# Two transformer layers on one core: score and transpose banks of the second attention, the order around the first FFN's batch edges, and the loop on TensorE in the first attention

## The chip, the cores and the metric

The kernel runs on one core of a Trainium2 chip, as a program written out by hand for five engines: PE (TensorE; its weight loads are listed as PEld), DVE (VectorE), ACT (ScalarE), POOL (GpSimd) and SP (SyncE, which issues DMAs). Each engine runs its own list of instructions in order, and semaphores order them against each other. The metric is the device time of the whole program in microseconds (us).

## The reference, cut to what matters

Eight batches of 256 tokens with 256 channels go through two layers. Each layer is an attention and a feed-forward part, both with a modulated layer norm ahead and a gate behind.

```python
x = L0_attn_x                                        # (8, 256, 256)
h = _layernorm(x, axis=-1) * (1 + ca) + sa
x = x + ga * _L0_attn_ref(h, L0_attn_w_qkv, L0_attn_w_out)     # 16 heads of 128
h = _layernorm(x, axis=-1) * (1 + cb) + sb
x = x + gb * _L0_ffn_ref(h, L0_ffn_lut, L0_ffn_gate_idx, L0_ffn_up_idx, L0_ffn_down_idx)
...
h = _layernorm(x, axis=-1) * (1 + ca) + sa
x = x + ga * _L1_attn_ref(h, L1_attn_Wqkv, L1_attn_Wproj, ...) # 16 heads, two queries each
h = _layernorm(x, axis=-1) * (1 + cb) + sb
x = x + gb * _L1_ffn_ref(h, L1_ffn_gate_w, L1_ffn_w1, L1_ffn_w2)
```

The second attention is a differential one: for each head, two softmaxes over the same keys' positions, of two sets of queries and keys of dimension 8, and one is subtracted from the other before the values (dimension 16) are weighted.

```python
A1 = _causal_sdpa(q1, k1, v)
A2 = _causal_sdpa(q2, k2, v)
diff = A1 - lam * A2
rms = jnp.sqrt(jnp.mean(diff * diff, axis=-1, keepdims=True) + EPS)
diff = diff / rms
diff = (1.0 - LAMBDA_INIT) * diff
```

The first FFN is a SwiGLU with 688 inner channels and weights looked up in a table of 16 values; the second is a mixture of 8 experts, of which two count for each token.

## The kernel before, in words

Four stages follow each other: first attention (to about 652 us), first FFN (667 to 797), second attention (802 to 1125) and the experts (1150 to the end). In all, batches come one after another, numbered from 0 to 7 (B is 8), and each engine has its own program of a batch. Most matrix products are done in three terms: each operand is split into a high half (ACT copies it, rounded) and a low half (DVE subtracts), and PE's helper `three` (L1419) multiplies high by high, high by low and low by high. PSUM has eight banks, `bank[0]` to `bank[7]`; tr_ps is bank 6 and y_ps is bank 7.

**First attention.** A batch has 16 steps, one per head. At step i PE makes queries and keys of head i, scores of head i-1, transposes the probabilities of i-2, weights the values of i-3 and projects i-4; DVE takes the maximum (L1056), ACT the exp, DVE the rest. On PE, batch 0 is written out, batches 1 to 6 are a loop of three rounds with two batches each (`pe.Fori(1, B - 1, 2)`, L1535), and batch 7 is written out again. DVE has a loop of the same kind (L1125), ACT one with a round per batch (L767). The input of the next batch is prepared at steps 9 to 13.

**First FFN.** A batch has six chunks (FK is 6) of 128 inner channels; the last holds 48. For chunk k PE makes gate and up into bank k % 4, ACT the silu (L797), DVE the product (L1157) and its low half (L1163), and PE's `down` adds the product of weights and chunk to bank 7, two chunks later. Within the batch the next batch's input is prepared: POOL fetches it (`next_input`, L612) and makes the reciprocal deviation (`rstd_stage`, L494), DVE normalises it (L979), PE transposes it (`prep`, L1433), ACT scales it (L705), and DVE's `prep_low` makes the halves that PE multiplies with: a cast (L993), then a subtraction (L995), at the last chunk. PE starts a batch only when that subtraction is done (h_ok). The input lies in h for even batches and in h_work for odd ones. POOL also prepares later stages there: per batch a memset of 1,024 columns of the second attention's query buffers (L624) and a `job`, which splits 1,024 columns of weights into halves (two casts L576, two subtractions L577) and starts the load of a later piece.

**Second attention.** A batch has 16 steps again (`head_step`). At step i PE makes the scores of head i+1 (`score`, L1618 and, for the mask, L1623): first those of the second half of the tokens (t = 1, 256 keys), into one of banks 1, 3 and 0, then those of the first half (t = 0), into bank 2 or 5. "Second queries" in this document's words for the change are the queries of that second half of the tokens. SCORES_IN names the bank of each head; a head's scores wait until the exp of the head that had the bank before is done (e_exp). DVE takes the maxima (L1223), ACT the exp of the four pieces with their sums (L824), DVE the difference of the two softmaxes (L1243), which it makes two heads behind the exp. Three heads behind, PE transposes the difference in three blocks of 128 x 128 into bank 4 (L1637, it waits for e_diff of the head and for t_ok of the head before, the end of ACT's copy out of the bank), ACT copies them to SBUF (L833), and one head later PE weights the values (L1651 to L1654). In every step PE's order is scores, transposes, values, and then the rest: at step 0 the values' own projection, at step 4 the transposes of the next input, at steps 6 and 8 the narrow projections of queries and keys of the next batch, at step 10 the transposes of the batch before's output (ACT copies them, L845), at step 12 its output projection. Batch 0 and batch 7 are written out, batches 1 to 6 loop, one per round.

## Time and profile before

| | |
|---|---|
| time before, median of 3 runs | 1370.07 us (1369.93, 1370.07, 1372.97) |
| profiled execution: its own time | 1370.72 us |
| its span | 1369.2 us |
| mean granted clock of TensorE | 0.981 of full |
| PE busy | 1277.4 us, 93% of the span |
| PEld busy | 1220.5 us, 89% |
| DVE busy | 1060.2 us, 77% |
| ACT busy | 789.8 us, 58% |
| POOL busy | 412.0 us, 30% |
| chain that ended last, by engine | PE 68%, ACT 10%, DVE 10%, issue 6%, POOL 3%, DMA 2% |

The shares are means over the whole span. Each of the four stages has its own mix, so the rows further down are read by stage. "Issue" in the chain is time in which the engine waited for nothing that the profile shows. The mean of the granted clock hides some stretches of a few us, at starts of stages and behind pauses of PE, in which it is half.

### The profile page before, as it was taken

Reading aid. Unit: us, or ns where it says so; the run is one execution under the profiler, and the core shown is the slowest. Engines: PE = TensorE matmul, PEld = TensorE weight load, DVE = VectorE, ACT = ScalarE, POOL = GpSimd, SP = SyncE. Lnnn points to the kernel's source line nnn. Section 1 sums busy time; section 2 is a strip of 40 time slices with the busy share of each in tenths; the row PEclk is TensorE's granted clock in tenths of the full one; section 3 lists DMA queues with packets and bytes.
Section 4 is the critical chain, followed back from the end, with each engine's and each line's share of the span. In section 5 each row is a group of like instructions: output and inputs, shape, how many; then the busy total and the mean of one; then the engine's idle time right before and its main releaser. Section 6 shows DMA issues by size and latency. Waiting matters only on the chain.

```text
span 1369.2 us, 30270 instructions
## 1 busy us (share of the span) xinstructions
PE 1277.4 (93%) x10004; PEld 1220.5 (89%) x10004; DVE 1060.2 (77%) x2550; ACT 789.8 (58%) x2574; POOL 412.0 (30%) x325
## 2 busy tenths in 40 slices
PE   5999999999999999999799978989999987999998
PEld 5999999899998999999688867888888876999997
DVE  4778888688887878888656659999999984666665
ACT  4555555555555565555434448889899982333333
POOL 3433416051331606143344431333212223111211
PEclk9999999999999999999999979999999998999999
DMA  6510101000000100001332254444344400001101
GB/s 232 154 56 3 42 1 43 3 24 20 24 20 3 43 1 24 20 24 66 96 93 69 63 153 132 140 130 126 115 115 146 139 23 24 24 24 35 33 23 39
DMA packets 51252, 87.20 MB, mean 64 GB/s; under 512 B 4944, under 2 KB 25728, under 8 KB 51104
## 3 DMA queue, kind: packets, MB, share of 16 engines
q1 hardware_dynamic: 45552, 64.24, 15.6%
q0 software_dynamic: 5456, 21.61, 5.1%
q8 instruction: 63, 1.03, 0.3%
q14 instruction: 37, 0.30, 0.1%
q10 hardware_dynamic: 144, 0.02, 0.0%
HBM read 58.44 MB, written 30.02 MB: 65 GB/s over the span
## 4 chain that ended last, share of the span: by engine, by line
PE 68%; ACT 10%; DVE 10%; issue 6%; POOL 3%; DMA 2%; SPq 0%; DVEq 0%; ACTq 0%; POOLq 0%
PE bank L1419 58%; PE bank L1517 4%; ACT pt_f L824 3%; ACT work L824 3%; DVE nmax L1223 3%; ACT raw L833 1%; PE bank L1433 1%; PE bank L1410 1%; PE bank L1637 1%; DVE work L1243 1%; DMA v<-stack_rows 1%; PE bank L1715 1%; DVE spare L979 1%; DMA stack_rows<-qk 1%; ACT qk L784 1%
## 5 line engine op out<-in xcount | busy, mean ns | idle before, releaser
L539 POOL TENSOR_TENSOR raw<-raw 128x624 f32<-128x624 f32 x105 | 164.8, 1569 | 345.4 <-DVE raw L1074 341.6
L1419 PE MATMUL bank<-h,W 128*128 128x256 f32 x1728 | 241.5, 291 | 8.7 <-DVE h L995 6.8
L1419 PEld LDWEIGHTS bank<-h,W 128*128 128x128 f32 x1728 | 220.7, 195 | 9.7 <-issue 4.4
L740 ACT ACTIVATE ot<-bank 128x256 fp32r<-128x256 f32 x128 | 49.3, 385 | 199.3 <-PE bank L1419 199.3
L1419 PE MATMUL bank<-h_work,W 128*128 128x256 f32 x1032 | 142.5, 287 | 10.6 <-issue 6.6
L1223 DVE TENSOR_REDUCE nmax<-bank 128x2 f32<-128x256 f32 (+1 forms) x256 | 129.3, 547 | 13.3 <-PE bank L1623 13.3
L1419 PEld LDWEIGHTS bank<-h_work,W 128*128 128x128 f32 x1032 | 128.5, 190 | 11.9 <-issue 11.9
L745 ACT ACTIVATE bank<-bank,nmax 128x256 f32<-128x256 f32 x256 | 114.2, 446 | 16.4 <-DVE nmax L1056 15.2
L1419 PE MATMUL bank<-pt,W 128*128 128x256 f32 x816 | 120.2, 285 | 1.7 <-DVE pt L1351 0.7
L824 ACT ACTIVATE work<-bank,nmax 128x128 f32<-128x128 f32 (+1 forms) x256 | 106.8, 465 | 22.5 <-DVE nmax L1223 22.4
L1419 PE MATMUL bank<-qk 128*128 128x256 f32 x768 | 114.8, 286 | 4.6 <-DVE work L1081 4.5
L1419 PE MATMUL bank<-ot,W 128*128 128x256 f32 x768 | 114.8, 286 | 2.5 <-DVE ot L1061 2.5
L1419 PE MATMUL bank<-pt,v 128*128 128x256 f32 x768 | 115.5, 286 | 1.1 <-DVE pt L1091 1.0
L732 ACT ACTIVATE qk<-bank 128x512 fp32r<-128x512 f32 x128 | 76.6, 598 | 68.0 <-PE bank L1419 66.8
L871 ACT ACTIVATE work<-bank 128x256 f32<-128x256 f32 x88 | 33.8, 384 | 136.3 <-PE bank L1419 136.3
L824 ACT ACTIVATE pt_f<-bank,nmax 128x128 f32<-128x128 f32 (+1 forms) x256 | 106.0, 453 | 9.2 <-DVE nmax L1223 9.2
L1419 PEld LDWEIGHTS bank<-pt,W 128*128 128x128 f32 x816 | 106.3, 191 | 3.7 <-DVE pt L1163 2.4
L1419 PEld LDWEIGHTS bank<-qk 128*128 128x128 f32 x768 | 102.1, 193 | 5.6 <-issue 5.3
L1419 PEld LDWEIGHTS bank<-pt,v 128*128 128x128 f32 x768 | 101.2, 192 | 4.8 <-issue 2.3
L1419 PEld LDWEIGHTS bank<-ot,W 128*128 128x128 f32 x768 | 101.3, 192 | 3.4 <-DVE ot L1061 3.4
L494 POOL TENSOR_TENSOR rstd<-ve,mhalf 128x2 f32<-128x2 f32 x33 | 23.6, 715 | 266.3 <-DVE ve L965 266.2
L1050 DVE TENSOR_TENSOR qk<-bank,qk 128x512 fp32r<-128x512 f32 x128 | 87.4, 683 | 17.0 <-ACT qk L732 16.7
(193 smaller groups left out, 3082.5 us busy)
## 6 DMA issues: line engine op xcount, KB each, us to landing
stack_rows<-qk SPq DMA_DIRECT2D x64, 256.0 KB, 3.0
x_cur<-x_steps SPq DMA_DIRECT2D x32, 256.0 KB, 3.0
W<-stack_rows SPq DMA_DIRECT2D x16, 512.0 KB, 4.1
spare<-x_steps POOLq DMA_DIRECT2D x25, 256.0 KB, 3.2
raw<-wqkv SPq DMA_DIRECT2D x12, 512.0 KB, 4.5
x_steps<-xn SPq DMA_DIRECT2D x24, 256.0 KB, 2.2
v<-stack_rows SPq DMA_DIRECT2D x32, 128.0 KB, 4.2
W<-stack_rows SPq DMA_DIRECT2D x32, 128.0 KB, 4.5
```

The costliest lines, as they stand in the source:

```text
L494: nc.gpsimd.tensor_tensor(rstd[:, :], ve[:, :], mhalf[:, 0:TT], ALU.pow).then_inc(rstd_ok, 1)
L539: nc.gpsimd.tensor_tensor(decoded, decoded, entries(j), ALU.add).then_inc(pchain, 1)
L732: nc.scalar.activation(qk[:, i % 2, 0].rearrange("p m n -> p (m n)"), bank[i % 2][:, :], ACT.Copy).then_inc(qk_hi, 1)
L740: nc.scalar.activation(ot[:, n % 4, 0, :], bank[4][:, 0:T], ACT.Copy).then_inc(o_hi, 1)
L745: last = nc.scalar.activation(bank[2][:, t * T:(t + 1) * T], bank[2][:, t * T:(t + 1) * T], ACT.Exp, bias=nmax[:, n % 2, t:t + 1], accum_o ...
L784: nc.scalar.activation(qk[:, 0, x].rearrange("p m n -> p (m n)"), narrow_ps(x, first)[:, :], ACT.Copy).then_inc(c_hi, 1)
L824: last = nc.scalar.activation(pc(i)[:, m, t * P:t * P + keys], scores(i, t)[:, m * keys:(m + 1) * keys], ACT.Exp, bias=nmax1[:, i % 4, t, ...
L871: nc.scalar.activation(sg[:, k % 2, :], bank[k % 3][:, 0:T], ACT.Silu).then_inc(eg_silu, 1)
L1050: nc.vector.tensor_tensor(qk[:, i % 2, 1].rearrange("p m n -> p (m n)"), bank[i % 2][:, :], qk[:, i % 2, 0].rearrange("p m n -> p (m n)"). ...
L1223: last = nc.vector.tensor_reduce(nmax1[:, i % 4, t, :], scores(i, t)[:, 0:2 * keys].rearrange("p (m n) -> p m n", m=2), AX, ALU.max, negat ...
L1419: ins = nc.tensor.matmul(ps, w(j, wp), m(j, mp), start=(first and j == 0 and a == 0), stop=(last and j == n - 1 and a == 2), **kw)
L1517: last = nc.tensor.transpose(bank[3][:, k * T + q * P:k * T + (q + 1) * P], probs[:, n % 2, q, k * P:(k + 1) * P], ident[:, :])
```

## The change

1. First attention, PE: the loop is gone. Batches 1 to 6 are written out like 0 and 7. DVE and ACT keep their loops.
2. Second attention, scores: SCORES_IN becomes i % 2, so t = 1 goes into banks 1 and 3 alone, and a head's scores wait for the exp of the head two before, where it was three before in most cases.
3. Second attention, transposes: `turned(n)` gives bank 4 for even heads and bank 0 for odd ones. The transposes of head n wait for ACT's copy of head n-2 and no longer of n-1; ACT copies from the same bank.
4. First FFN, DVE: `prep_low` stands at chunk 4 and no longer at the last chunk (batches 0 to 6).
5. First FFN, PE: the transposes of the next input, at chunk 3, stand behind `down(b, 0)` and no longer ahead of it (batches 0 to 6).
6. First FFN, POOL: before its memset and its job, POOL waits for h_ok of the next batch, the end of `prep_low`'s subtraction. The eighth memset moves to batch 0, the last rstd to batch 6 behind that wait, and zero_ok is signalled in batch 6.

```diff
--- before.py
+++ after.py
@@ -28,7 +28,7 @@
 EK = EI // P
 NORM_AT, PREP_AT, NARROW_AT, OUT_AT, DIFF_AT = 0, 4, (6, 8), 4, 10
 LO_ROWS = ((2, 3), (1, 3))
-SCORES_IN = [i % 3 for i in range(H1 - 1)] + [1]
+SCORES_IN = [i % 2 for i in range(H1)]
 STEPS = 4 * B
 OFF = 8
 PIECE = 1024
@@ -186,7 +186,11 @@
 
         def scores(i, t):
 
-            return bank[(1, 3, 0)[SCORES_IN[i]] if t else (2, 5)[i % 2]]
+            return bank[(1, 3)[SCORES_IN[i]] if t else (2, 5)[i % 2]]
+
+        def turned(n):
+
+            return bank[(4, 0)[n % 2]]
 
         WVP = W[:, C0 + 8192:C0 + 10240].rearrange("p (l n) -> p l n", l=2)
         WV1 = WVP[:, :, 0:512].rearrange("p l (c n) -> p l c n", c=CC)
@@ -616,14 +620,19 @@
             for j in range(RING):
                 fetch(j)
             for b in range(B):
-                rstd_stage(B + b + 1)
                 if b < B - 1:
+                    rstd_stage(B + b + 1)
                     next_input(b + 1)
-                else:
-                    pool.wait_ge(xn_ok, at(xn_ok, 2 * B))
-                link(nc.gpsimd.memset(zeros[b].bitcast(F32), 0.0))
+                pool.wait_ge(h_ok, at(h_ok, B + b + 1))
+                if b == B - 2:
+                    rstd_stage(2 * B)
+                if b == 0:
+                    link(nc.gpsimd.memset(zeros[B - 1].bitcast(F32), 0.0))
+                if b < B - 1:
+                    link(nc.gpsimd.memset(zeros[b].bitcast(F32), 0.0))
+                if b == B - 2:
+                    pool.sem_inc(zero_ok, 1)
                 job(b)
-            pool.sem_inc(zero_ok, 1)
             pool.wait_ge(down_done, at(down_done, B - 1, FK - 1))
             def router(b):
 
@@ -830,7 +839,7 @@
                 if n >= 0 and cur or n < 0 and prev:
                     act.wait_ge(t_full, at(t_full, b, n))
                     act.wait_ge(av_done, at(av_done, b, n - 2))
-                    nc.scalar.activation(ptf[:, n % 2, :], bank[4][:, 0:384], ACT.Copy).then_inc(t_ok, 1)
+                    nc.scalar.activation(ptf[:, n % 2, :], turned(n)[:, 0:384], ACT.Copy).then_inc(t_ok, 1)
                 if i == 3 and cur:
                     act.wait_ge(v1_full, at(v1_full, b))
                     act.wait_ge(av_done, at(av_done, b - 1, H1 - 1))
@@ -1149,7 +1158,7 @@
                     prep_low(b + B + 1, dst=h_early)
                 if k in (3, 4) and final:
                     narrow(0, k - 3, first=True)
-                if k == FK - 1 and cur and not final:
+                if k == 4 and cur and not final:
                     prep_low(b + B + 1, dst=coming)
                 if cur:
                     dve.wait_ge(gu_lo, at(gu_lo, b, k - 2))
@@ -1532,12 +1541,9 @@
                             pe.wait_ge(h_hi, at(h_hi, 0))
                         modulation(x)
             pe.wait_ge(pool_used, len(on_pool))
-            with pe.Fori(1, B - 1, 2) as b:
-                for side in (1, 0):
-                    for i in range(H0):
-                        head_step(b + 1 - side, i, h=h_sides[side])
-            for i in range(H0):
-                head_step(B - 1, i, h=h_sides[1])
+            for b in range(1, B):
+                for i in range(H0):
+                    head_step(b, i, h=h_sides[b % 2])
             for i in range(5):
                 head_step(B, i, cur=False)
 
@@ -1577,12 +1583,14 @@
                     down(b, k - 2)
                 if k == 3 and prev:
                     finish(b + B - 1)
-                if k == (0 if final else 3) and cur:
+                if k == 0 and final:
                     prep(b + B + 1, xn_early, bank[4])
                 if k in (2, 3) and final:
                     narrow(0, k - 2, first=True, h=h_early)
                 if k == 3 and cur:
                     down(b, 0)
+                if k == 3 and cur and not final:
+                    prep(b + B + 1, xn_early, bank[4])
                 if k >= 3 and cur:
                     down(b, k - 2)
 
@@ -1632,9 +1640,9 @@
                 n = i - 3
                 if n >= 0 and cur or n < 0 and prev:
                     pe.wait_ge(e_diff, at(e_diff, b, n))
-                    pe.wait_ge(t_ok, at(t_ok, b, n - 1))
+                    pe.wait_ge(t_ok, at(t_ok, b, n - 2))
                     for k, lo in enumerate((0, P, 2 * P)):
-                        last = nc.tensor.transpose(bank[4][:, k * P:(k + 1) * P], pc(n)[:, 0, lo:lo + P],
+                        last = nc.tensor.transpose(turned(n)[:, k * P:(k + 1) * P], pc(n)[:, 0, lo:lo + P],
                                                    ident[:, :])
                     last.then_inc(t_full, 1)
                 n = i - 4
```

PE in the second attention's loop, step 8, with the scores of head 9 (bank of its second queries first), the transposes of head 5 and the values of head 4. W and v hold queries and keys, pt_f and work the differences, raw the copied transposes. Before:

```order
L1618 MATMUL bank1<-W 128x256 [waits e_exp]
L1618 MATMUL bank1<-W 128x256
L1623 MATMUL bank1<-mask_r,ident_r 128x2x128
L1615 REGISTER_ALU
L1618 MATMUL bank5<-W 128x128 [waits e_exp]
L1618 MATMUL bank5<-W 128x128
L1623 MATMUL bank5<-mask_r,ident_r 128x256
L1635 REGISTER_ALU [waits e_diff]
L1637 MATMUL bank4<-ident,work 128x128 [waits t_ok]
L1637 MATMUL bank4<-ident,work 128x128 x2
L1651 MATMUL bank7<-work,raw 128x128 [waits t_ok]
L1652 MATMUL bank7<-work,raw 128x128
```

After:

```order
L1626 MATMUL bank3<-W 128x256 [waits e_exp]
L1626 MATMUL bank3<-W 128x256
L1631 MATMUL bank3<-mask_r,ident_r 128x2x128
L1623 REGISTER_ALU
L1626 MATMUL bank5<-W 128x128 [waits e_exp]
L1626 MATMUL bank5<-W 128x128
L1631 MATMUL bank5<-mask_r,ident_r 128x256
L1645 MATMUL bank0<-ident,work 128x128 [waits t_ok,e_diff]
L1645 MATMUL bank0<-ident,work 128x128 x2
L1650 REGISTER_ALU
L1659 MATMUL bank7<-work,raw 128x128 [waits t_ok]
L1660 MATMUL bank7<-work,raw 128x128
```

The order of the kinds of work is the same; the scores' bank is 3 where it was 1, and the transposes stand in bank 0 where they were in bank 4 as those of the step before.

DVE in the first FFN, batch 1, chunks 3 to 5: products of silu and up (work) and their low halves (pt), the gated update (xn), and the two halves of the next input (here written h). Before:

```order
L1002 REGISTER_ALU
L1003 ISA [waits yt_full]
L1008 TENSOR_TENSOR xn<-x_cur,bank6 128x512 [waits x_load,x_store]
L1155 REGISTER_ALU
L1156 REGISTER_ALU [waits gu_lo]
L1157 TENSOR_TENSOR work<-work,bank0 128x256 [waits gu_silu]
L1163 TENSOR_TENSOR pt<-work,pt 128x256 [waits gu_hi]
L993 CAST h<-h_f 128x512 [waits h_hi]
L995 TENSOR_TENSOR h<-h_f,h 128x512 [waits h_high]
L1155 REGISTER_ALU
L1156 REGISTER_ALU [waits gu_lo]
L1157 TENSOR_TENSOR work<-work,bank1 48x256 [waits gu_silu]
```

After:

```order
L1011 REGISTER_ALU
L1012 ISA [waits yt_full]
L1017 TENSOR_TENSOR xn<-x_cur,bank6 128x512 [waits x_load,x_store]
L1002 CAST h<-h_f 128x512 [waits h_hi]
L1004 TENSOR_TENSOR h<-h_f,h 128x512 [waits h_high]
L1164 REGISTER_ALU
L1165 REGISTER_ALU [waits gu_lo]
L1166 TENSOR_TENSOR work<-work,bank0 128x256 [waits gu_silu]
L1172 TENSOR_TENSOR pt<-work,pt 128x256 [waits gu_hi]
L1164 REGISTER_ALU
L1165 REGISTER_ALU [waits gu_lo]
L1166 TENSOR_TENSOR work<-work,bank1 48x256 [waits gu_silu]
```

The cast and the subtraction moved from behind chunk 4's product and low half to ahead of them.

POOL in the first FFN, batch 1: rstd, fetch of the next input, memset, job. Before:

```order
L494 TENSOR_TENSOR rstd<-ve,mhalf 128x2 [waits var_ok]
L612 DMA spare<-x_steps 128x2x256 [waits x_store,xn_ok]
L624 MEMSET v 128x1024
L576 CAST W<-raw 128x512 [waits staged1,pchain2]
L577 TENSOR_TENSOR W<-raw,W 128x512 [waits pchain2]
L576 CAST W<-raw 128x512 [waits pchain2]
L577 TENSOR_TENSOR W<-raw,W 128x512 [waits pchain2]
L591 DMA raw<-w_gu 128x1024 [waits pchain2]
```

After:

```order
L498 TENSOR_TENSOR rstd<-ve,mhalf 128x2 [waits var_ok]
L616 DMA spare<-x_steps 128x2x256 [waits x_store,xn_ok]
L632 MEMSET v 128x1024 [waits h_ok]
L580 CAST W<-raw 128x512 [waits staged1,pchain2]
L581 TENSOR_TENSOR W<-raw,W 128x512 [waits pchain2]
L580 CAST W<-raw 128x512 [waits pchain2]
L581 TENSOR_TENSOR W<-raw,W 128x512 [waits pchain2]
L595 DMA raw<-w_gu 128x1024 [waits pchain2]
```

The rows stand in the same order; the memset, and all behind it, now waits for h_ok.

## Rows read from the trace of the kernel before

**Rows 1.** Stages: start:end, us, busy us (instructions) by engine, clock, DMA, GB/s:
```profile
102.58:652.10 549.52, 543.68 (x4207) 519.16 (x4205) 454.24 (x926) 309.74 (x871) 179.83 (x130) 0.99 0.07 23
...
802.36:1124.80 322.44, 291.71 (x2311) 272.62 (x2312) 296.80 (x788) 286.72 (x1208) 88.58 (x60) 0.98 0.40 117
```

**Rows 2.** Chain in order of time, first attention: start us, us, work:
```profile
180.24 5.11 PE bank L1419 x36
...
257.56 2.70 issue
260.25 6.72 PE bank L1419 x36
...
338.89 5.11 PE bank L1419 x36
...
497.40 5.11 PE bank L1419 x36
...
574.72 5.11 PE bank L1419 x36
```

**Rows 3.** PE's line L1535: count, ns min/median/max, first and last start:
```profile
L1535 PEldq COMPARE_BRANCH  x3: 83/3420/3617, 256.4 to 573.5; - x3
```

**Rows 4.** One window behind PE's second jump, columns of the first group:
```profile
419.00:422.10 3.10, 3.10 (x16) 3.10 (x16) 0.00 (x0) 0.46 (x1) 0.00 (x0) 0.50 0.03 8
```

**Rows 5.** DVE's L1125, 416 to 422; timelines (start, us, work) of DVE, PE:
```profile
L1125 DVEq COMPARE_BRANCH  x1: 63/63/63, 417.8 to 417.8; - x1
L1125 DVEq FUSED_REGOPS  x1: 63/63/63, 420.5 to 420.5; - x1
...
341.31 0.68 DVE L1050 TENSOR_TENSOR qk<-bank,qk 128x512 fp32r<-128x512 f32 x1
...
346.42 0.88 PE L1419 MATMUL bank<-qk 128*128 128x256 f32 x6
```

**Rows 6.** Waits in 640 to 790: us in total, times, longest:
```profile
PE bank L1419 <- DVE h_work L995: 4.0, 3, 1.5
PE bank L1419 <- DVE h L995: 3.8, 3, 1.3
...
PE bank L1433 <- DVE spare L979: 2.3, 5, 1.4
```

**Rows 7.** Timelines of DVE, POOL, first FFN; last row second attention:
```profile
710.91 0.42 DVE L1157 TENSOR_TENSOR work<-work,bank 128x256 f32<-128x256 f32 x1 [2.76 <-ACT work L797]
...
711.71 1.34 POOL L577 TENSOR_TENSOR W<-raw,W 128x512 fp32r<-128x512 f32 x1
...
711.83 1.50 DVE L993 CAST h_work<-h_f 128x512 fp32r<-128x512 f32 x1
...
1020.70 0.42 DVE L993 CAST h<-h_f 128x512 fp32r<-128x512 f32 x1
```

**Rows 8.** Timelines of ACT and PE, second attention, steps 6 and 10:
```profile
1022.01 0.60 ACT L833 ACTIVATE raw<-bank 128x384 f32<-128x384 f32 x1
...
1023.63 0.60 PE L1419 MATMUL bank<-h,W 128*128 128x256 f32 x3
...
1035.17 0.67 ACT L845 ACTIVATE W<-bank 128x512 fp32r<-128x512 f32 x1
```

**Rows 9.** Waits in 840 to 1120: us in total, times, longest:
```profile
PE bank L1637 <- ACT raw L833: 17.9, 36, 0.8
```

**Rows 10.** Timelines of ACT and PE, second attention, batch 5, step 0:
```profile
1006.68 0.56 ACT L833 ACTIVATE raw<-bank 128x384 f32<-128x384 f32 x1
...
1006.92 0.50 PE L1618 MATMUL bank<-W,v 128*128 128x256 f32 x2 [0.44 <-ACT pt_f L824]
...
1007.72 0.49 PE L1637 MATMUL bank<-ident,work 128*128 128x128 f32 x3
...
1008.63 0.60 PE L1419 MATMUL bank<-W,h 128*128 128x256 f32 x3
```

**Rows 11.** Timeline of PE behind the last batch of second attention:
```profile
1124.80 0.52 PE L1637 MATMUL bank<-ident,work 128*128 128x128 f32 x3 [0.84 <-ACT raw L833]
```

## The prediction

> **What bounds the kernel now.** I read the stages first, by busy time per engine over stretches [rows 1]. Over the 549.5 us of first attention after batch 0, PE is busy 543.7: PE bounds it, and only time in which PE stands counts. In second attention DVE is busy 297 of 322 us, PE 292 and ACT 287: no engine has much room, so there the chain of waits decides, not a busy share.
>
> Next, the chain in first attention. Each batch begins with a merged piece of 36 matmuls, so that its start dates the batch [rows 2]. The distances are 80.01 (180.24 to 260.25), 78.64 (to 338.89) and, at the end, 77.32 (497.40 to 574.72). The long batch contains 2.70 us of "issue": PE waits for nothing. At 256.4 stands PE's own loop branch, L1535: three executions, 83 ns when it falls through, 3,420 and 3,617 ns when it jumps [rows 3]. After the jump PE runs at half its clock for a while: granted 0.50, the 1.2 GHz level [rows 4]. That is why the batch behind the jump is long too.
>
> In the first FFN I looked at who waits for whom. PE waits for h three times, 3.8 us, for h_work three times, 4.0 us, and for spare five times, 2.3 us [rows 6]. The first two are the batch boundaries: the low half of the next batch's input comes from DVE too late. Why, the timeline shows: DVE's cast L993 takes 1.50 us beside POOL's L577, which starts 0.12 before it and runs 1.34; the same cast takes 0.42 in second attention, where POOL does not work then [rows 7]. And DVE sat idle 2.76 us just before, at L1157.
>
> In second attention I followed one full batch. Of PE's steps there, all have the order: scores of head i+1, transposes of i-3 (L1637), values of i-4, then whatever else the step has. At the steps with the narrow projections (6 and 8) and with the output projection (12), the chain runs through PE: exp ends, ACT copies (L833), PE transposes, values, projection, ACT. The first: the copy starts at 1022.01, the projection at 1023.63, 1.62 later; in between the transposes have waited for the copy [rows 8, 9]. The other two repeat it with 1.54 and 1.62.
>
> **The change, part by part.** The sum is made on the profiled execution, 1370.72 us (span 1369.2 and 1.5 around it); the median of three runs is 0.65 less.
>
> *First attention without PE's loop.* The loop has three rounds, so two jumps. One costs 80.01 - 77.32 = 2.69 in its batch and 78.64 - 77.32 = 1.32 in the next, by the slow clock; the second jump repeats the pattern with 2.49 and 1.38. Together 7.9 us. Batch 0 and batch 7 are written out in the kernel before and show no such stall, so I expect none from more code. But something is late next: DVE keeps its loop L1125. Its branch at 417.8 is followed by the next DVE instruction of the loop at 420.5, 2.7 later [rows 5], and now that hides in PE's stall. Where DVE does not jump, at batch 4, its first op of the new batch, L1050, starts at 341.31, and PE comes to the scores that need what DVE does behind it at 346.42 [rows 5]. With the jump L1050 would start about 2.0 later. The max, the copy and the exp behind it follow at their own pace, and bank 2, which the scores need, comes free at about 346.75 by the lengths of those ops at that boundary: 0.35 late. The low half of the probabilities is late by another 0.45. I charge 0.8 per jump, an estimate. Bounds: nothing, or the whole 2.0 to 2.3 per jump. Term: -7.9 + 1.6 = **-6.3**, between -7.9 and -3.3.
>
> *First FFN.* The cast and subtraction (L993, L995) move ahead of DVE's multiply of chunk 4, into the 2.76 us in which DVE idles; POOL now waits for their end before its memset and weight splitting, so the cast takes 0.42 and not 1.50. Both together take 1.0 us and fit. h is then ready some 3 us earlier, and the boundary waits go: six of them, 3.8 + 4.0 [rows 6]; the seventh batch boundary has a gap of the same kind, for which I put the mean, 1.3. That is 9.1. On PE the transposes of the next input move behind six matmuls, which cover part of the 2.3 us for spare: 1.5. Against it: POOL's jobs now overlap the start of the next batch, and each L577 can hold up a DVE op by up to its 1.34. PE works at most a chunk behind DVE, so most of that is covered; I take 0.3 per batch, 2.1 in all, an estimate. POOL's extra memset in batch 0 makes its job longer and may make one rstd late; this lies in the same 2.1. Between 0 and 1.34 per batch, 9.4. Term: -9.1 - 1.5 + 2.1 = **-8.5**, between -10.6 and -1.2, and I take the upper part because the ops that would wait have a chunk to spare.
>
> *Second attention.* Here the two halves of the change work against each other. With a second bank for the transposed differences PE need not wait for ACT's last copy. But the second queries' scores of head i+1 now go into the bank of head i-1, not of i-2. PE takes instructions in order, and the scores stand ahead of the transposes: PE stands before the scores until the whole exp of i-1 is done. The kernel before already has this pattern at one step of each batch: head 1, whose bank was last used by head 15. There the copy starts at 1006.68, the scores at 1006.92 after 0.44 of waiting for ACT, and the projection of the values at 1008.63 [rows 10]. From copy to projection it takes 1.95, against 1.62 and 1.54 where the transposes waited. So at steps 6, 8 and 12 the chain becomes longer by 0.33, 0.41 and 0.33. At step 10, ACT's copy of the output differences (L845, at 1035.17 [rows 8]) finds its transposes 0.33 later; it starts right behind ACT's other copy today, so nearly all of that counts, and I take 0.27. A full batch gets 1.34 longer; six of them 8.0. Batch 0 has only the narrow projections, 0.74; batch 7 only the other two, 0.60. The drain after batch 7 has no scores, so there the second bank does help: a wait of 0.84 whose three transposes, 0.52, would now run inside it [rows 11]: -0.5. Term: 8.0 + 0.74 + 0.60 - 0.5 = **+8.9**. Bounds: the new wait could be hidden (0, or a gain, below), or also make DVE's max late (below). I take the middle since the pattern itself stands in the trace.
>
> Sum: -6.3 - 8.5 + 8.9 = -5.9, so 1364.8 profiled and **1364.2** as a median.
>
> **Rivals.** *The second bank wins.* If the scores' wait is hidden, the waits of L1637 for ACT's copy leave the chain. From 840 to 1120 they are 17.9 us in 36 times [rows 9]. By that mean, 0.5, some three a batch on the chain are 1.5, and seven batches 10 in all. That gives 1370.1 - 14.8 - 10 = 1345; with the term at zero it is 1355. For it: PE stands at exactly these places. Against it: head 1's pattern, where scores take 0.80 (1006.92 to 1007.72) and nothing hides them [rows 10]. The Trainium skill, page "Perfetto Trace Analysis", section "Matmuls", says that independent groups should rotate through several PSUM banks so that one's evacuation overlaps the next one's matmuls. By that rule the transposes gain; but the scores are such a group too and lose a bank, and the rule does not say which counts more. No run here shows it yet. Chance 0.14.
>
> *DVE's jump takes the place of PE's.* If the 2.0 to 2.3 pass to PE whole, first attention gains 3.3 and not 6.3: 1367.2. For it: DVE works on the same batch's edge, and PE needs its result a step later. Against: PE's 5 us of other work between L1050 and its use. Chance 0.13.
>
> *Slower: scores, max and exp become a ring.* With the new rule the max of head i+1 can start 0.8 after the exp of i-1 has ended at the earliest (wait and scores of head 1, 1006.92 to 1007.72 [rows 10]), and its own exp must wait for it while ACT has only one exp and a copy to do. DVE has other work in its queue. If each of 16 heads is late by 0.1, a batch loses 1.6 and eight lose 12.8: 1377. It decides from 0.08 a head (1374.2). For it: DVE is the busiest engine there. Against: in the batch read DVE comes to each max only after the new scores would be done. Chance 0.14.
>
> *The written-out code does not help.* If PE stalls on code as often as before, 6.3 are missing: 1370.5. Against: batch 7. Chance 0.07.
>
> **How the numbers follow.** The forecast has 0.52, with its own range 1360 to 1367.5. Faster, same and slower are told apart at 0.3%, about what a measurement of this kernel can tell from no change: 4.1 us, so 1366.0 and 1374.2. Faster: 0.42 of the forecast, 0.14 of the second bank's case, 0.04 of DVE's jump, 0.60. Same: 0.10 of the forecast, 0.09 of DVE's jump, 0.06 of useless code, 0.25. Slower: 0.14 of the ring and 0.01 beside, 0.15. The range reaches from 1354.5, which holds half of the second bank's case, to 1371, and leaves out the ring.
>
> **What would show it.** Right: no "issue" piece at the ends of first attention's rounds and all batches near 77.3 to 78.1, with a granted clock of 1.00 behind the edges; in the FFN the cast at 0.4 and batches shorter by some 1.2 us; in second attention PE waiting before L1618 (L1626 in the changed file) for ACT's exp in most steps, hardly before the transposes, and full batches 1.3 us longer than before. Wrong: batches as long as before or shorter there; DVE's maxima waiting for PE in many heads; FFN boundaries that still wait for h; or a PE gap of over 1.5 us at batches 3 and 5.

## The result, and the profile after

The changed kernel takes **1358.88 us** as a median of five runs (1355.52 to 1360.96), the kernel before 1369.93 beside it: 11.05 us less, a ratio of 0.992 with a 95% interval of 0.9902 to 0.9937. The forecast was 1364.2, faster, with a range from 1354.5 to 1371. The profiled execution took 1358.03, with a span of 13.0 us less than before. Page of the changed kernel: span, busy time by engine, and the chain by engine.

```profile
span 1356.2 us, 30182 instructions
...
PE 1272.3 (94%) x10004; PEld 1222.1 (90%) x10004; DVE 1063.6 (78%) x2550; ACT 788.3 (58%) x2574; POOL 413.9 (31%) x325
...
PE 72%; ACT 10%; DVE 10%; issue 4%; POOL 2%; DMA 1%; SPq 0%; DVEq 0%; ACTq 0%; POOLq 0%
```

"Issue" fell from 6% of the chain to 4%, PE's share rose from 68% to 72%. By stage, from the traces, in us. First attention runs from DVE's first subtraction of batch 1 to its last of batch 7, the FFN from there to the last silu, second attention from its first maximum to its last, and the rest from there to PE's end:

| | first attention | FFN | second attention | rest |
|---|---|---|---|---|
| before | 544.6 | 141.0 | 317.5 | 242.8 |
| changed | 536.9 | 127.9 | 325.0 | 244.6 |
| difference | -7.7 | -13.1 | +7.5 | +1.7 |
| forecast | -6.3 | -8.5 | +9.4 | -0.5 |

(The forecast's +8.9 contains the drain, -0.5, which falls into the rest.) What is missing to 13.0 lies ahead of batch 1 and between the FFN and second attention, 0.7 and 0.8 less; these two stretches differ by 2.4 and 2.1 us among all kernels below and follow no edit.

The same two windows by stage as in [rows 1], moved to the stages' places in the changed kernel:

```profile
101.86:643.63 541.77, 540.33 (x4207) 516.15 (x4205) 453.61 (x926) 308.97 (x871) 179.67 (x130) 1.00 0.07 23
779.97:1109.93 329.96, 291.15 (x2315) 275.42 (x2315) 297.59 (x788) 286.69 (x1209) 89.82 (x60) 0.97 0.38 115
```

PE now fills first attention but for 1.4 us (540.3 of 541.8). In second attention all three engines worked as long as before, in a stretch 7.5 us longer: only waiting was added.

**First attention.** The chain in order of time, as in [rows 2]; the starts of batches 2, 4, 6 and 7:

```profile
179.28 5.09 PE bank L1428 x36
...
334.24 5.09 PE bank L1428 x36
...
489.10 5.09 PE bank L1428 x36
...
566.24 5.11 PE bank L1428 x36
```

Batches 2 and 3 take 154.96 together, batches 4 and 5 154.86. Before, 180.24 to 338.89 was 158.65. PE's own pieces of "issue" at these edges, 2.70 us in [rows 2], are gone, and its granted clock is 1.00 over the stage. But at the edges to batches 3 and 5 the chain now runs through DVE, and there "issue" stands in it again, DVE's:

```profile
258.91 1.97 issue
...
413.91 1.86 issue
```

What is left is DVE's jump. DVE and PE at batch 3:

```profile
258.23 0.68 DVE L1100 TENSOR_TENSOR pt<-bank,pt 128x512 fp32r<-128x512 f32 x1
261.00 0.69 DVE L1059 TENSOR_TENSOR qk<-bank,qk 128x512 fp32r<-128x512 f32 x1 [2.08 <-issue]
...
264.41 0.95 PE L1428 MATMUL bank<-qk 128*128 128x256 f32 x6 [0.33 <-DVE work L1090]
265.51 0.98 PE L1428 MATMUL bank<-pt,v 128*128 128x256 f32 x6 [0.16 <-DVE pt L1100]
```

DVE idles 2.08 us for no cause that the trace shows, and PE waits 0.33 and 0.16 for what DVE makes behind it.

**First FFN.** PE at the edge from batch 3 to 4: the last six matmuls of a chunk's gate (h_work), six of `down` (pt), and the next batch's first (h). The kernel before, then the changed one:

```profile
726.24 0.87 PE L1419 MATMUL bank<-h_work,W 128*128 128x256 f32 x6
727.22 0.98 PE L1419 MATMUL bank<-pt,W 128*128 128x256 f32 x6
729.46 1.70 PE L1419 MATMUL bank<-h,W 128*128 128x256 f32 x12 [1.26 <-DVE h L995]
```

```profile
711.67 0.87 PE L1428 MATMUL bank<-h_work,W 128*128 128x256 f32 x6
712.39 0.98 PE L1428 MATMUL bank<-pt,W 128*128 128x256 f32 x6
713.21 1.60 PE L1428 MATMUL bank<-h,W 128*128 128x256 f32 x12
```

From the `down` to the next batch it took 2.24 us, of which the trace calls 1.26 idle; now it takes 0.82. The difference is 1.42, so the stop cost 0.16 more than its gap. The row above, 0.98 against 0.72, shows a smaller stop for the low half of chunk 4 that went too. DVE and POOL at the same edge:

```profile
710.08 0.43 DVE L1002 CAST h<-h_f 128x512 fp32r<-128x512 f32 x1 [0.79 <-ACT h_f L714]
...
711.30 0.95 POOL L632 MEMSET v<- 128x1024 f32 x1 [2.28 <-DVE h L1004]
...
713.01 1.29 POOL L581 TENSOR_TENSOR W<-raw,W 128x512 fp32r<-128x512 f32 x1
...
713.33 1.24 DVE L1172 TENSOR_TENSOR pt<-work,pt 128x256 fp32r<-128x256 f32 x1
```

The cast takes 0.43, POOL starts behind the subtraction, and its L581 now stretches DVE's L1172 (1.24 where it takes 0.42 alone). PE does not wait for that. Once it does wait for POOL: in batch 1, POOL's first job, with two memsets and the scaling of the weights, makes the next rstd late.

```profile
680.31 0.72 POOL L498 TENSOR_TENSOR rstd<-ve,mhalf 128x2 f32<-128x2 f32 x1
...
681.86 0.66 PE L1442 MATMUL bank<-ident,spare 128*128 128x128 f32 x4 [0.96 <-DVE spare L988]
```

PE stands 0.96 us for the normalised input, and batch 1 takes 14.2 us where batches 2 to 6 take 13.2 to 13.3.

**Second attention.** What PE waits for from batch 1 to the end: us in total, times, longest.

```profile
PE bank L1626 <- ACT pt_f L833: 16.3, 28, 0.9
...
PE bank L1626 <- ACT work L833: 12.9, 21, 1.0
```

29.2 us in 49 waits stand before the scores. Waits of the transposes (L1645) for ACT's copy, 17.9 us in [rows 9], are gone. Step 6 of batch 4, ACT and PE:

```profile
963.09 0.59 ACT L842 ACTIVATE raw<-bank 128x384 f32<-128x384 f32 x1
...
963.36 0.50 PE L1626 MATMUL bank<-W,v 128*128 128x256 f32 x2 [0.93 <-ACT work L833]
...
964.16 0.49 PE L1645 MATMUL bank<-ident,pt_f 128*128 128x128 f32 x3
...
965.07 1.67 PE L1428 MATMUL bank<-h,W 128*128 128x256 f32 x12
```

From the copy to the projection it takes 1.98 us, where [rows 8] had 1.62 and [rows 10], the pattern at step 0, had 1.95; at steps 8 and 12 of the same batch it takes 1.91 and 1.90. Full batches from 3 on take 40.9 to 41.3 us, where they took 39.6 to 40.0: 1.06 to 1.30 more, forecast 1.34. Batches 0, 1 and 2 do not follow this: they changed by -0.4, +2.1 and +0.4. In batch 1 of the changed kernel the granted clock stands at half for 3.4 us, from 832.5 on; the other two are open.

**The rest** is 1.7 us longer, though its drain is shorter. It is the clock. PE's first 5.6 us in the experts, before and after; columns as in [rows 1]:

```profile
1149.84:1155.44 5.60, 5.60 (x47) 5.60 (x48) 2.11 (x6) 2.40 (x6) 0.00 (x0) 1.00 0.29 94
```

```profile
1134.24:1139.84 5.60, 5.60 (x28) 5.60 (x28) 1.77 (x4) 0.69 (x2) 0.00 (x0) 0.51 0.31 94
```

PE is busy in both, but at half the granted clock in the second it does 28 matmuls and not 47.

### The profile page after: what moved, and what is told of

Same layout as the page of the kernel before. It is cut to its first block, busy times and chain, and to the rows that moved or that the text cites. A ratio compares the mean times of both kernels' runs of the same rounds, so it can differ in the third digit from the quotient of the medians.

```text
span 1356.2 us, 30182 instructions
## 1 busy us (share of the span) xinstructions
PE 1272.3 (94%) x10004; PEld 1222.1 (90%) x10004; DVE 1063.6 (78%) x2550; ACT 788.3 (58%) x2574; POOL 413.9 (31%) x325
## 4 chain that ended last, share of the span: by engine, by line
PE 72%; ACT 10%; DVE 10%; issue 4%; POOL 2%; DMA 1%; SPq 0%; DVEq 0%; ACTq 0%; POOLq 0%
PE bank L1428 59%; PE bank L1526 4%; ACT pt_f L833 3%; ACT work L833 3%; DVE nmax L1232 3%; PE bank L1626 2%; PE bank L1442 1%; PE bank L1631 1%; PE bank L1645 1%; PE bank L1451 1%; ACT bank L754 1%; PE bank L1723 1%; DVE work L1252 1%; PE bank L1419 1%; DVE spare L988 1%
## 5 line engine op out<-in xcount | busy, mean ns | idle before, releaser
L1059 DVE TENSOR_TENSOR qk<-bank,qk 128x512 fp32r<-128x512 f32 x128 | 87.5, 684 | 12.7 <-ACT qk L741 8.4
```

The lines of the kernel that those rows point to most:

```text
L1059: nc.vector.tensor_tensor(qk[:, i % 2, 1].rearrange("p m n -> p (m n)"), bank[i % 2][:, :], qk[:, i % 2, 0].rearrange("p m n -> p (m n)"). ...
```

## The experiments

Eleven kernels, each beside the kernel before. Stages as in the table above:

| kernel | time, us | ratio to before (95%) | first att. | FFN | second att. | rest |
|---|---|---|---|---|---|---|
| 1: part 1 | 1362.87 | 0.9949 (0.9931 to 0.9968) | 537.1 | 141.9 | 317.1 | 245.2 |
| 2: parts 4, 5, 6 | 1359.49 | 0.9916 (0.9895 to 0.9937) | 544.7 | 128.4 | 317.1 | 246.4 |
| 3: parts 2, 3 | 1376.45 | 1.0042 (1.0029 to 1.0055) | 541.3 | 141.4 | 325.9 | 244.8 |
| 4: parts 1, 4, 5, 6 | 1350.63 | 0.9857 (0.9836 to 0.9877) | 536.9 | 127.9 | 316.5 | 245.2 |
| 5: part 2 | 1378.15 | 1.0059 (1.0039 to 1.0078) | 543.6 | 141.4 | 325.6 | 245.4 |
| 6: all, transposes first | 1350.65 | 0.9866 (0.9843 to 0.9889) | 537.1 | 127.8 | 318.7 | 242.1 |
| 7: as 4, DVE's loop gone | 1348.64 | 0.9845 (0.9821 to 0.9868) | 534.9 | 130.3 | 316.8 | 244.3 |
| 8: part 6 | 1364.78 | one run | 543.0 | 137.5 | 316.4 | 244.6 |
| 9: part 4 | 1358.93 | one run | 544.4 | 129.8 | 316.8 | 245.2 |
| 10: part 5 | 1367.02 | one run | 541.8 | 139.9 | 317.3 | 245.4 |
| 11: as 6, DVE's loop gone | 1349.74 | 0.9856 (0.9829 to 0.9882) | 535.1 | 129.3 | 318.5 | 242.0 |

**1. PE's loop alone.**

```diff
-            with pe.Fori(1, B - 1, 2) as b:
-                for side in (1, 0):
-                    for i in range(H0):
-                        head_step(b + 1 - side, i, h=h_sides[side])
-            for i in range(H0):
-                head_step(B - 1, i, h=h_sides[1])
+            for b in range(1, B):
+                for i in range(H0):
+                    head_step(b, i, h=h_sides[b % 2])
```

> The kernel before with part 1 alone: PE's loop of the first attention written out. Theory (two jumps of PE cost 2.7 us of stall and 1.2 to 1.3 us of half clock each, DVE's jump gives back 0.7 to 0.8 of it): first attention from batch 1 on 7.0 to 7.8 us shorter, time 1362 to 1363 where the kernel before has 1369.9; pairs of batches 3 and 4, and 5 and 6, take 155 us together where they took 158.6. Rival (DVE's jump takes PE's place): 3.3 us shorter, 1366.6, with gaps of PE of about 2 us at batches 3 and 5. Rival (code is fetched as late as before): no change, 1370.

Measured: 7.4 us faster than the 1370.28 beside it, first attention 7.5 shorter than in the profiled execution before, pairs of batches 155.2 and 154.9. PE does not stall in the written-out code, and DVE's jump gives back a small part of a jump's 4.

**2. The FFN's three edits alone.**

```diff
-                if k == FK - 1 and cur and not final:
+                if k == 4 and cur and not final:
                     prep_low(b + B + 1, dst=coming)
...
+                pool.wait_ge(h_ok, at(h_ok, B + b + 1))
...
+                if k == 3 and cur and not final:
+                    prep(b + B + 1, xn_early, bank[4])
```

> The kernel before with parts 4, 5 and 6 alone, the first FFN. Theory (a stop of PE costs 0.2 to 0.3 us more than its gap, since PE also drains and fills again, and POOL's work is hidden): batches 2 to 6 take 13.2 us where they took 15.3, the stage is 13 us shorter, time 1357. Rival (the stage gains only the gaps that the trace of before shows, less 0.3 a batch for POOL; what more the changed kernel gained came from another part): batches of 14.0, 8.5 us shorter, 1361.4.

Measured: 1359.49, 10.8 us less than before. The stage is 12.7 us shorter, batches 2 to 6 take 13.1 to 13.3. So the gain above the forecast belongs to the FFN itself. The time gained less than the stage because the rest took 246.4 here; the last paragraph on experiments 8 to 10 is on that.

**3. The banks alone.**

```diff
-SCORES_IN = [i % 3 for i in range(H1 - 1)] + [1]
+SCORES_IN = [i % 2 for i in range(H1)]
...
-                    pe.wait_ge(t_ok, at(t_ok, b, n - 1))
+                    pe.wait_ge(t_ok, at(t_ok, b, n - 2))
...
-                        last = nc.tensor.transpose(bank[4][:, k * P:(k + 1) * P], pc(n)[:, 0, lo:lo + P],
+                        last = nc.tensor.transpose(turned(n)[:, k * P:(k + 1) * P], pc(n)[:, 0, lo:lo + P],
```

> The kernel before with parts 2 and 3 alone, the banks of the second attention. Theory (PE stands ahead of the scores until the whole exp of the head two before is done; transposes and the rest stand behind it): full batches 1.1 to 1.3 us longer, at about 41.0 us, the stage 7 to 9 us longer, its drain 0.7 shorter, time 1376.5 to 1378. Rival (the second bank for transposes wins by itself, and the loss in the changed kernel comes from the other parts): 1360 to 1366. Rival (nothing decided by banks): 1370.

Measured: 6.2 us slower, the stage 8.4 longer, full batches at 41.0. So these two parts of the change lose, whatever stands ahead of them.

The same run shows that the half clock behind a jump does not always come. This kernel keeps PE's loop, and in its window behind the second jump, as in [rows 4], the granted clock was 1.00 and not 0.50:

```profile
417.10:420.20 3.10, 3.10 (x26) 3.10 (x27) 0.70 (x2) 0.60 (x1) 0.00 (x0) 1.00 0.05 11
```

Its batches behind the jumps take 77.16 both, by the chain's pieces, where they took 78.64 and 78.70 in the profiled execution before. Seven of the kernels here have PE's loop (before, 2, 3, 5, 8, 9 and 10), so there are 14 jumps. Behind eight of them, with stops of PE of 2.38 to 2.87 us, the granted clock fell to half; behind six, with stops of 2.42 to 2.82, it stayed full. Experiment 8 has one of each:

```profile
259.23:262.33 3.10, 3.10 (x15) 3.10 (x16) 0.00 (x0) 0.14 (x1) 0.00 (x0) 0.52 0.03 8
417.62:420.72 3.10, 3.10 (x26) 3.10 (x27) 0.69 (x1) 0.60 (x1) 0.00 (x0) 1.00 0.04 11
```

First attention follows that: 541.3 and 541.8 us in the two profiles without a fall, 543.0 and 543.6 with one, 544.4 to 544.7 with two.

**4. Everything but the banks.** Against the changed kernel:

```diff
-SCORES_IN = [i % 2 for i in range(H1)]
+SCORES_IN = [i % 3 for i in range(H1 - 1)] + [1]
...
-                    pe.wait_ge(t_ok, at(t_ok, b, n - 2))
+                    pe.wait_ge(t_ok, at(t_ok, b, n - 1))
```

and the transposes all in bank 4 again.

> Parts 1, 4, 5 and 6 together, so the changed kernel with the banks of the second attention as before. Theory (stages follow each other and the gains add up): 20 us shorter than before, 1349 to 1351, so 8 to 10 us shorter than the changed kernel; batches of the second attention at 39.6 to 40.0. Rival (the parts share a gain, such as the clock at the start of a stage): over 1354. Rival (the banks gain something that the first attention and the FFN need): no faster than the changed kernel, 1358.9.

Measured: 1350.63, 19.7 us less than before and 8.3 less than the changed kernel. The gains of the stages add up.

**5. Two banks for the scores, one for the transposes.** Only SCORES_IN and the list of its banks change.

> The kernel before with part 2 alone: two banks for the scores of the second queries, the transposes stay in one bank, and bank 0 is unused. Theory (once PE stands ahead of the scores until the exp of the head two before is done, ACT's copy that the transposes need ends while the scores run, 0.4 against 0.8 us, so the second bank for transposes has nothing left to hide): full batches at 41.0 us like those of parts 2 and 3 together, time 1376 to 1377.5. Rival (the second bank is worth 0.5 us at three places of a batch and hides a part of the loss): batches at 42.5, time 1386 or more.

Measured: 1378.15, the stage as long as in experiment 3 (325.6 against 325.9), full batches at 41.0. PE's waits before the scores, from batch 1 on:

```profile
PE bank L1618 <- ACT pt_f L824: 15.7, 27, 1.0
...
PE bank L1618 <- ACT work L824: 13.1, 21, 1.0
```

28.8 us in 48 waits, against 17.9 us in 36 before the transposes in [rows 9]. With PE held before the scores, the second bank for transposes has nothing to hide in the stage. (The rest is 0.6 longer than in experiment 3, less than what the clock does there.)

**6. The changed kernel, transposes ahead of the scores.**

```diff
-                if cur and i + 1 < H1:
-                    score(b, i + 1)
-                elif cur and following:
-                    score(b + 1, 0)
                 n = i - 3
                 if n >= 0 and cur or n < 0 and prev:
...
                     last.then_inc(t_full, 1)
+                if cur and i + 1 < H1:
+                    score(b, i + 1)
+                elif cur and following:
+                    score(b + 1, 0)
                 n = i - 4
```

> The changed kernel with one thing moved on PE in the second attention: the transposes of head i-3 stand ahead of the scores of head i+1 and no longer behind them; the values stay behind. Theory (the loss of the two banks is PE's order: the transposes, 0.36 us, stand in line behind a wait that they don't need, and everything behind them is late by that at the steps with projections): full batches 39.6 to 40.0 us where the changed kernel has 40.9 to 41.3, time 1350 to 1352, as good as the old banks. Rival (the wait for exp itself sets the pace, through scores and maxima, whatever stands behind it): batches at 41.0, 1358.9. Rival (the scores become late by the transposes at the steps where PE doesn't wait): over 41.5, 1362 or more.

Measured: 1350.65, 8.2 us less than the changed kernel; full batches 39.9 to 40.1. ACT and PE at step 6 of batch 4:

```profile
956.69 0.49 PE L1641 MATMUL bank<-ident,pt_f 128*128 128x128 f32 x3
...
957.69 0.59 ACT L842 ACTIVATE raw<-bank 128x384 f32<-128x384 f32 x1
...
957.96 0.51 PE L1626 MATMUL bank<-W,v 128*128 128x256 f32 x2 [0.78 <-ACT work L833]
...
959.35 1.67 PE L1428 MATMUL bank<-h,W 128*128 128x256 f32 x12
```

The transposes start 1.27 us ahead of the scores, in time in which PE would have stood before these. From copy to projection it takes 1.66 and not 1.98. PE still waits before the scores nearly as often as in the changed kernel:

```profile
PE bank L1626 <- ACT work L833: 10.7, 21, 0.8
PE bank L1626 <- ACT pt_f L833: 10.3, 25, 0.5
```

46 waits, 21.0 us, where it was 49 and 29.2; the transposes now take a part of that time. So most of the loss was not the wait for the exp as such but what stood behind it in PE's queue. Not all: the stage takes 318.7 us, 6.3 less than in the changed kernel but 2.2 more than with the old banks in experiment 4. (The times are equal, 1350.65 and 1350.63, but the profiled execution of experiment 6 was its fastest, 1346.74, with a rest of 242.1 against 245.2, so here the stages are compared.)

**7. DVE's loop of the first attention written out too**, with parts 1, 4, 5 and 6.

```diff
-            with dve.Fori(1, B - 1, 2) as b:
-                for side in (1, 0):
-                    for i in range(H0):
-                        head_step(b + 1 - side, i, coming=h_sides[1 - side])
-            for i in range(H0):
-                head_step(B - 1, i, coming=h_sides[0])
+            for b in range(1, B):
+                for i in range(H0):
+                    head_step(b, i, coming=h_sides[1 - b % 2])
```

> Parts 1, 4, 5 and 6, and DVE's loop of the first attention written out too. Theory (what is left at batches 3 and 5 is DVE's jump, 2.1 us of idle of which PE sees 0.7): pairs of batches 3 and 4, and 5 and 6, take 154.3 us where they take 154.9, time 1349.4 against 1350.6 with DVE's loop, and no idle of DVE without cause there. Rival (DVE's longer program makes it stand for its code elsewhere): 1352 or more, with new idle stretches of DVE. Rival (PE hides DVE's jump): 1350.6.

Measured: 1348.64, the lowest median of all (the interval overlaps that of experiment 11); pairs of batches take 154.0. DVE at the edge to batch 3:

```profile
258.78 0.68 DVE L1096 TENSOR_TENSOR pt<-bank,pt 128x512 fp32r<-128x512 f32 x1
259.38 0.68 DVE L1055 TENSOR_TENSOR qk<-bank,qk 128x512 fp32r<-128x512 f32 x1
```

The next batch's first op follows at once. The stage is 2.0 shorter than in experiment 4, a little more than the 1.2 expected. But the FFN's column is 2.5 longer, and it is the clock again: the 14 us from 10 us behind the stage's end on, in experiment 7 and then in 4.

```profile
650.00:664.00 14.00, 10.45 (x45) 9.46 (x46) 6.43 (x10) 6.43 (x10) 2.66 (x5) 0.52 0.32 90
```

```profile
652.10:666.10 14.00, 9.97 (x65) 9.18 (x66) 7.94 (x15) 7.69 (x14) 2.68 (x5) 0.88 0.41 137
```

The mean granted clock was 0.52 against 0.88. Experiment 11 lost 1.5 us at this place, with 0.67. Whether the clock falls earlier there because of the edit or by chance isn't settled by two profiles, and the times of 7 and 4 overlap (1347.17 to 1351.15 against 1349.43 to 1352.11).

**8, 9, 10. The FFN's edits one by one.** Their diffs are the three pieces of experiment 2's, POOL's with its moved memset, and PE's with the line that it replaces.

> The kernel before with part 6 alone: POOL waits for h_ok before its memset and its job. Theory (the boundary wait of the first FFN is DVE's cast beside POOL's subtraction): the cast takes 0.42 us and not 1.50, the low half is ready 1.1 earlier, batches 2 to 6 take 14.1 us where they took 15.3; PE's stop for the transposes of the next input stays. Rival (POOL's job, now later, makes the next batch's deviation late): 15 us or more, with DVE waiting for rstd.

> The kernel before with part 4 alone: DVE's cast and subtraction for the next input at chunk 4, POOL as before. Theory (DVE idles 2.7 us at that place, and the low half is then done well before the edge even if POOL slows the cast): boundary waits gone, batches 2 to 6 at 13.7 us, the stop for the transposes of the next input (0.5) still there. Rival (part 4 needs part 6: the cast collides with POOL's job at the new place too and makes the product of chunk 4 late): 14.5 us or more.

> The kernel before with part 5 alone: PE's transposes of the next input behind six matmuls of down. Theory (these cover the wait for DVE's normalised input, which is 0.2 of gap and 0.3 of draining and filling PE): batches 2 to 6 at 14.8 us where they took 15.3, boundary waits of 1.25 as before. Rival (the transposes are later, so is all behind them up to the low half, and the boundary takes it back): 15.3 us.

Measured, POOL's wait (8): batches 2 to 5 at 14.2 to 14.3, the cast at 0.42, as expected. Batch 6 took 15.5 as before: there DVE's statistics for the second attention stand ahead of the cast, and PE still waits 1.38 at the edge. And batch 1 took 16.7, since POOL's first job, with two memsets and the scaling, made its rstd late:

```profile
709.38 0.42 DVE L998 CAST h_work<-h_f 128x512 fp32r<-128x512 f32 x1
```

```profile
688.93 0.74 POOL L494 TENSOR_TENSOR rstd<-ve,mhalf 128x2 f32<-128x2 f32 x1
...
690.50 0.66 PE L1438 MATMUL bank<-ident,spare 128*128 128x128 f32 x4 [3.04 <-DVE spare L984]
```

PE stands 3.04 us for that input. The rival was right for one batch in seven, and in the changed kernel 0.96 us of it is left.

`prep_low` at chunk 4 (9): batches at 13.5 to 13.7, as expected or a little better, and 11.2 us of the 12.7 by itself. POOL's memset and cast run beside it at the new place, and the two ops take 0.51 and 0.97, where the changed kernel has 0.43 and 0.69:

```profile
703.89 0.51 DVE L993 CAST h_work<-h_f 128x512 fp32r<-128x512 f32 x1 [0.52 <-ACT h_f L705]
704.43 0.97 DVE L995 TENSOR_TENSOR h_work<-h_f,h_work 128x512 fp32r<-128x512 f32 x1
```

PE's transposes behind `down` (10): batches 2 to 5 at 14.9 to 15.0, 0.3 to 0.4 less where 0.5 was expected; batch 6 took 15.5 as before. PE has no stop for the input, but the edge takes part of it back, 1.55 us where it was 1.25:

```profile
721.68 0.83 DVE L993 CAST h<-h_f 128x512 fp32r<-128x512 f32 x1
722.54 1.64 DVE L995 TENSOR_TENSOR h<-h_f,h 128x512 fp32r<-128x512 f32 x1
...
724.33 1.69 PE L1419 MATMUL bank<-h,W 128*128 128x256 f32 x12 [1.55 <-DVE h L995]
```

Both ops are stretched there (0.83 and 1.64).

The column "rest" says what the clock does by itself. The experts' code is the same in all kernels. The rest takes 242.8 in the profiled execution before, 242.0 and 242.1 in experiments 6 and 11, and 244.3 to 246.4 in all others. In these three the granted clock over PE's first 5.6 us in the experts is 1.00, in the other ten 0.50 to 0.57; from there to PE's end it takes 214.3 to 214.5 us in the three and 216.4 to 217.1 in the ten. Which of the edits, if any, decides the clock isn't settled.

**11. Transposes first, and DVE's loop written out.**

> The changed kernel with the transposes ahead of the scores in the second attention, and DVE's loop of the first attention written out. Theory (the two gains are in different stages and add up): 1.9 us shorter than with DVE's loop, 1348.7; second attention's batches at 39.9 us, pairs of batches of the first attention at 154.0. Rival (none of both is new against the old banks): no faster than the old banks with DVE's loop written out, 1348.6, so that neither order of the banks wins.

Measured: 1349.74. The gain of DVE's loop is there in the stage (2.0 us), and 1.5 of it is lost at the FFN's start; the second attention is 1.8 longer than with the old banks. By their medians neither order of the banks beats the other; in the stage the old banks are ahead by 1.8 here and 2.2 in experiment 6, by one profile each. Not tried: the transposes first with the old banks, so what that order is worth by itself is not shown; parts 4 and 5 without 6; and a half bank for each head's scores of the first queries, which would leave a bank for the transposes beside three for the second queries; PE would write and DVE read one bank with nothing that orders them.

## Why the prediction was right, and where a size was off

**First attention**: the mechanism held. PE's jumps cost what was read, PE does not stall in the written-out code, and DVE's jump exposes 0.33 + 0.16 of gaps at batch 3, 0.8 forecast; experiment 7 puts the whole exposure at 1.0 a jump. One sign that the forecast named came in half: PE's "issue" pieces are gone from the chain, but DVE's stand in their place. The stage gained 7.7 and not 6.3. The rest is no jump: batches without one are 0.2 shorter too (77.28 to 77.04 for batch 1). Two of a batch's merged pieces of 33 matmuls took 4.52 or so in the trace before and take 4.46 now. It goes with the loop: batch 7, which is written out in both kernels, takes 72.84 and 72.85 from DVE's first subtraction to its last, with the pieces at 4.43 to 4.46 in both. In a batch of the loop PE's queue has 28 register operations that the written-out code lacks; that they are what costs is not shown. The term also took the half clock behind a jump, 1.3, as certain, and experiment 3 shows that it isn't: there the jumps cost 2.4 each, and against the profiles of 3 and 10 the stage gains 4.4 and 4.9 and not 7.7.

The Trainium skill, page "Runtime: NRT & Kernel Launch", section "Instruction fetch mechanics", says that a taken branch to code outside the window that is loaded forces a fetch, while sequential code is loaded ahead. The traces agree in kind: 83 ns when the branch falls through against 3.4 and 3.6 us in [rows 3], no such stop of PE in experiment 1, and none of DVE in experiment 7. Nor does each jump cost as much: PE's loop here has 2,563 instructions a round in the trace, weight loads among them, while its three later loops in the same kernel, with 469, 668 and 951, jump in 0.21 to 0.24 us. The page gives no price.

**First FFN**: the term that was mis-sized, -8.5 where -13.1 came. Its direction and its places were right. Three things were off. It charged 0.3 a batch, 2.1 in all, for POOL's work beside the next batch; DVE's op is stretched (1.24), but PE does not wait for that, and the late rstd that it thought possible costs 1.0 in batch 1 alone. It counted gaps, and a stop costs more than its gap: 0.16 at the edge, and at the transposes the pieces around the stop show 0.53 where the gap was 0.22 (from the start of each group of four transposes to the start of the next piece, 0.83 + 0.41 before against 0.36 + 0.35 now, both in batch 3; 0.06 of it goes since `down` is now cut in two). And a small stop for the low half of chunk 4, 0.26, wasn't counted, since its gap is 0.12. Per batch 2.1 instead of 1.2. The bound of 10.6 had the same fault, so the stage fell outside it. Which edit brings it the forecast did not say; experiment 9 shows that `prep_low`'s place is nearly all, 11.2 of 12.7: it stands in DVE's idle time and no longer at the edge. What POOL's wait adds beside the other two parts is not shown.

That the stop at the edge costs 0.16 beyond its gap is near what the Trainium skill, page "TensorE: Matmul & The Clock Gate", section "Single matmul latency", gives a single bf16 matmul at the full clock beside its streaming, a constant of about 166 ns. The ends of matmuls in the profile are modelled, though, so the gap is no measurement of that constant. The trace agrees in kind: the cast took 1.50 in [rows 7], where POOL's L577 began 0.12 ahead of it and ended 1.22 into it, and 0.42 in experiment 8, where POOL waits.

**Second attention**: right in its steps, and 1.9 too high in its sum, 1.3 of it in batches 0 to 2. The wait moved from the transposes to the scores, copy to projection took 1.98 (1.95 forecast), a full batch 1.06 to 1.30 more (1.34), from the last maximum to the experts' first work of PE it is 27.6 us and not 28.3, 0.7 shorter (0.5). The rival by which the second bank wins is refuted by experiments 3 and 5. The ring of scores and maxima can be no more than a small part: in 6, where PE's waits for exp stay, full batches take 39.9 to 40.1.

**The sum** was 5.1 us short of the measured 11.05, and 7.1 short by the profiled executions, 5.9 against 13.0. There the FFN brought 4.6 more than its term, second attention lost 1.9 less, first attention gained 1.4 more, and the stretches between the stages 1.5 that no term had. The rest went the other way, by 2.2: the 2.5 us that the clock took in the experts was not foreseen, and one profile of the kernel before does not show it. All terms erred to one side, so it is luck that the clock brought the sum nearer; the time would lie in the range without this too.

## What to carry to other kernels

When a bank is given from one user to another on an in-order engine, ask which wait will stand first in that engine's queue and what lies behind it: most of the loss here was not the wait but 0.36 us of work that stood behind it for no reason, and one reordering gave back 6.3 of the stage's 7.5 us. Count a stop of PE from the start of the work before it to the start of the work after it, not by its gap. And look at each engine's jump in a long loop: here PE stopped for 2.4 to 2.9 us at each and DVE for 2.1, and the second stop showed, with 1.0 us of time, only when the first was gone.

## What the runs showed of the hardware that was not expected

The granted clock fell to half behind a stop of PE of 2.4 to 2.9 us in eight cases and stayed full in six, with the same code of the stage, and in experiments 5 and 8 both in one execution ([rows 4], experiments 3 and 8). A fall cost 1.3 to 1.5 us behind each jump of the profile before, and the length of the stop does not tell the cases apart. At the start of the experts it was full in the profiled execution before and half for 5.6 us in the changed one, with the same code and PE busy in both. The five times of the changed kernel lie 5.4 us apart; the clock is a part of that whose size these runs don't give.
